# Transposed probabilities in steps of two tiles on TensorE, with new order strings and banks

## What was changed

TensorE's stream of transposes yields after two tiles, 0 and 1 or 2 and 3, where it yielded after each; so its strings have 32 letters T for a batch and no longer 64. The streams of the other engines keep one letter for each tile. All strings of the first attention and its banks are new, and so are most of those of the experts' stage; no instruction is added or removed. The core of the diff, with a part of TensorE's, VectorE's and the banks' strings:

```diff
         def turns(b):
             for hd in range(H0 * b, H0 * (b + 1)):
-                for t in range(T):
-                    turn(hd, t)
+                for half in range(2):
+                    turn(hd, 2 * half)
+                    turn(hd, 2 * half + 1)
                     yield
...
     "tensor": dict(
-        first=("JJTTJJTTSSSSAJJOOTJTSTSTJSSATTJJOOTTSJSJASSTTSJOOSJTTSSTJATJSOOTTJSJASSTTSJOOSJTTSSTJATJSOOTTJSJ"
-               "ASSTTSJOOSJTTSSTJATJSOOTTJSJASSTTSJOOSJTTSSTJATJSOOTTJSJASSTTSJOOSJTTSSTJATJSOOTTJSJASSTTSJOOSJT"
-               "TSSTJATJSOOTTSSSJAJOOTTSTSTSSA"),
-        middle=("JJOTTOJTJTSSJAXXJSXSOTTXOTSTSJJASSTJOOTJTSSTJAJSSOTOTXXJSTSTXJASSTTXOOJJTXTSSJXAJSSOTTOXJJTTSSSS"
-               "JATTXXOOTJTXSSJAXJSSXOTTOJXSTTSJASSTTXOOJJTSTSJXAXJSSOTTOXXJTSTSXJASSTTJOOXTJTSSJAXJSSOTTOXSSXJT"
-               "TJSSAXTTJOOXTJTXSSJAXJSSOTTOJJXTTSSSSJATTXJOOTTSSSSJAJOTOTTSTSSSA"),
+        first=("JJJTJTSSSSAJJJTOOSSSTSJAJJOOTTSSSSJAJJOOSSTTSSJAJJOOTTSSSSJAJJOOSSTTSSJAJJOOTTSSSSJAJJOOSSTTSSJA"
+               "JJOOTTSSSSJAJJOOSSTTSSJAJJOOTTSSSSJAJJOOSSTTSSJAJJOOTTSSSSJAJJOOSSTTSSJAJJOOTTSSSSJAJOOSSTTSSA"),
+        middle=("JJOOTJJSTSSSAXXJJOOXTXSSTSSJAJTJOOJSTSSSJAJJJOOTTSSSSAXXJOOTXXJSTSXSASXJJOOTTSSSSXAJJOOTJXTJSSAX"
+               "SSXJXJOOXTSSTSSJAXJOOTJXTJSASSSJJXOXOSTSXTSSXAJJXOOTXJJSTSSSJAXJOOTTSSSSJAXXJOOTXJJSXTSXSSJAXJOO"
+               "TTSSSSXAJJOOTJJSTXSSSJAJTOOSSTSSA"),
...
     "vector": dict(
-        first=("IIXJTTJJTTJCCBCBCABIBIIJJITXCJTTCTBBCIIBCJBAITITJXJCBTTCIBJIJCACBBTITCJICBBIJTTICCBBIIATTJJCBTTC"
...
+        first=("IIJTTJTCCTJBCBCXBBIIIAJITJTJCXCBTTCBCBBIIIJAIXJJTTCTTCBCBCBBIIIJAIJJCCTTTTBCBCBBIIIJAIJJTTCTTCB"
...
     "banks": dict(
         begin="012345",
-        first=("012345023140253140253124053140253140325410235410235410243150243510423510423510452130452310542310"
...
+        first=("012345034120413520412305413025413025341025341025341025341025134025134025134025134025413025413025"
...
```

More of the change, by code:

```diff
@@ L133 @@
     "tensor": dict(
-        first=("JJTTJJTTSSSSAJJOOTJTSTSTJSSATTJJOOTTSJSJASSTTSJOOSJTTSSTJATJSOOTTJSJASSTTSJOOSJTTSSTJATJSOOTTJSJ"
-               "ASSTTSJOOSJTTSSTJATJSOOTTJSJASSTTSJOOSJTTSSTJATJSOOTTJSJASSTTSJOOSJTTSSTJATJSOOTTJSJASSTTSJOOSJT"
-               "TSSTJATJSOOTTSSSJAJOOTTSTSTSSA"),
-        middle=("JJOTTOJTJTSSJAXXJSXSOTTXOTSTSJJASSTJOOTJTSSTJAJSSOTOTXXJSTSTXJASSTTXOOJJTXTSSJXAJSSOTTOXJJTTSSSS"
-               "JATTXXOOTJTXSSJAXJSSXOTTOJXSTTSJASSTTXOOJJTSTSJXAXJSSOTTOXXJTSTSXJASSTTJOOXTJTSSJAXJSSOTTOXSSXJT"
-               "TJSSAXTTJOOXTJTXSSJAXJSSOTTOJJXTTSSSSJATTXJOOTTSSSSJAJOTOTTSTSSSA"),
[L140 to L144, removed]
+        first=("JJJTJTSSSSAJJJTOOSSSTSJAJJOOTTSSSSJAJJOOSSTTSSJAJJOOTTSSSSJAJJOOSSTTSSJAJJOOTTSSSSJAJJOOSSTTSSJA"
[3 more added lines that the diff above has]
+               "TTSSSSXAJJOOTJJSTXSSSJAJTOOSSTSSA"),
+        last=("JJOOTJJSTSSSAJJJOOTSSTSSJXAXJXXOOTTJSSASSJJOOTJTJJASSXXSSOOJSXXSTSTSJAXJXOOTTSSXASSXJXJOOXTXJJST"
+               "XSSSAXJJOOTTSXASSSJXJXOOTXJJXTSSXSSAXJJOOTTSSXASSJJOXOXTJXJSTSXXASSJXJOOTTSSSSAXJJOOTXJJSTSSSJAJ"
+               "JOOTSSTXSSXJJATTXJOOXXASSSSXXTOOTAOO"),
+        experts_first="EEEEEXXEXXEEEEEEEEEEEEEXXEEXXEEEXEEXEEXXXXXEEXEEXEEXXXXXEEXEEXEEXXXXXEXEXEEEXEXEXXXXXXX",
+        experts_middle="EEEEEEEEEEEEEEEEEEEEXXEEEXEXEXEEEEEEEEEEEEEEXEEEXEEEEEEE",
         experts_last="EEEEEEEEEEEEEEEEEEEEEEEEEEEEEEEEEEEEEEEEEEEEEEEEE",
@@ L147 @@
     "scalar": dict(
[L148 to L158, removed]
+        first=("JTTJJTXTJWWWWWSWSAXJSJSTJTWWTTSJSSASJJWTTTTWWWSJSSASJWWJTTTTSJSSASJJWTTTTWWWSJSSASJWWJTTTTSJSSAS"
+               "JJWTTTTWWWSJSSASJWWJTTTTSJSSASJJWTTTTWWWSJSSASJWWJTTTTSJSSASJJWTTTTWWWSJSSASJWWJTTTTSJSSASJJWTTT"
+               "TWWWSJSSASJJTTTTSJSSASJJJTTTTSJSSASJTTTTSSASS"),
+        middle=("JJTTJJTTXXXXSASXSSJXJXTTXXXTTSSXXJSSAXJTTJJTTSJSASSJJJTTTTXXXXSSAXSXSJTTXXXJTTXXSSASSJJTTTTSSXXS"
+               "SAJJTTJTTJSSAXXXSJSXJXTTXTTSSJSSAJTTJXTTXJSASJSJSXTTSXTTXXSSASJJXXTTJJTTSJSSASXXJTTTTSJSSASXJTTX"
+               "XJJXTTSXXSJSSAJTTTTSXSXSASJJTTJJJTTSXJSSASJTTTTSXXXXASSS"),
+        last=("JJTTXJJTTSXSASJSJJTTXTTXXXSSJXSSAXJXXXXXTTTTXJXSSASJSJTTJTTJXXXXAJXXSSSJSXXXTTTSTSJSXXSAJTTTTXXS"
+               "SASJSXJXTTXXJJTTXXSSASSJJTTTTXXSASJSSJXTTXXJJXTTXXSSASSJJTTTTXSSXAJSSJXTTJXXJTTXXSXSAJSSJTTTTSSA"
+               "SSXXJJTTXJJTTXXXXSJSSASJJTTTTSSXXSJSJTTTTAXXJXAXSSSSTTTTA"),
+        experts_first=("EEEEEXXXXEEXXEEEXXXXXXEEXEEEEEEEXXXXEEEXXEEEXXXEXXEEEEEXXXXXXEXXEEEEEXXXXXXEXXEXXXXXEXEEEXXEEEEX"
+               "XXXXXXXXXXXX"),
         experts_middle="EEEEEEEEEEEEEEEXXEEXXXEEEEEEEEEEXEEEEEE",
@@ L177 @@
-        experts_middle="EEEEEEEEEEEEEEEEEEEEEEEEEXXEXEEXXXEXEEEEEEEEEEEEEEXEEEEEEEEE",
+        first=("IIJTTJJTCCTJBCBCXBBIIIAJITJTJCXCBTTCBCBBIIIJAIXJJTTCTTCBCBCBBIIIJAIJJCCTTTTBCBCBBIIIJAIJJTTCTTCB"
+               "CBCBBIIIJAIJJCCTTTTBCBCBBIIIJAIJJTTCTTCBCBCBBIIIJAIJJCCTTTTBCBCBBIIIJAIJJTTCTTCBCBCBBIIIJAIJJCCT"
+               "TTTBCBCBBIIIJAIJJTTCTTCBCBCBBIIIJAIJJCCTTTTBCBCBBIIIJAIJJTTCTTCBCBCBBIIIJAIJJCCTTTTBCBCBBIIIJAIJ"
+               "JJTTTTCCBCBCBBIIIJAIJCCTTTTBCBCBBAIIII"),
+        middle=("JJFFTXXXTXJTTJCCBCBCBBIIAIIJJTTCCBBTCTCBBIIIJIAJTTJCXJTTCBCBXCBXBIXIXIXIXAXJJJTTTTCCBCBCBBAXIIIX"
+               "IJTJTXXJTTCCBCBBIICABIXXIXJJXTTTCTCBCBCBBIIIIAJJTTXJTTCJCBBIIACXCBBXIJIXJXXTCTCBTTCBCBBIIIJIXAXX"
+               "JXTTJTTCJBICACBCBBIJIJIXXCTBTCIXTTCBCBBIXIAIJJXXTTXXXXJCJTTCBCBCBBIIIJAIJTTTCTCBCBCBBIIIJAXIXJTT"
+               "XJCJBXTCTCBCBBIIIXJIAXXXXJXTTTTCCBCBCBBIIIAIJJTTJCJBJTTCCBCBBIIIXJAIJTTXCXTTCBCBCBBAIIII"),
@@ new lines @@
+        last=("JJFFTXXXXTJTTJCCBCBCBBIIIAJIJJTCTCBBTTCCBBIIIJIAJTTTTCJCBBICIBCABXIXJXIXTXXTXXTTJJJCACBXCBCBXBII"
+               "IJIJXCCTTBCTBTXCBBIIIJIAXXJXTXTTTCCBBIICACBBXIJIXJXTTXXXJCJTTCBCBCBBIIIAIXXJXJXTTTTCBICACBCBBIXI"
+               "JIJXTTXJJXTCTCBCBCBBIXIXIAIXJXXJXTTTTCCBBIICACBBJIIJXXTTXJCJTTCBBXIXIXCACBBJIXIXXJXTTTTCCBCBCBBA"
+               "IIIIJJTTXXXJCJTTCBCBCBBIJIIAIJJTCTCBBTCCBTBIIJIIXXJTTTTAXJXXXCCBCBCBBIIIAIXTXTTTAFF"),
+        experts_first=("XXXXEEEEEEEEEEEEEEXXXXEXXXXEEEEEEXXEXEXEEEEXXXXEEEXXXXXEXEEXXXXEEEXXXXXEXEEXXXXXXXXEEEXXEXXXXEEE"
+               "EEXXXXXXXXXXX"),
@@ L178 @@
+        experts_middle="EEEEEEEEEEEEEEEEEEEEEEEXEEXEXEEXXXEXEEEEEEEEEEEEEEEEEXEEEEEE",
         experts_last="EEEEEEEEEEEEEEEEEEEEEEEEEEEEEEEEEEEEEEEEEEEEEEEEEEEE",
@@ L180 @@
     "gpsimd": dict(
[L181 to L188, removed]
+        first=("XXBNNWWWWWWNNNBNWWBNNNNWWWWBNNNNWWBNNNNWWWWBNNNNWWBNNNNWWWWBNNNNWWBNNNNWWWWBNNNNWWBNNNNWWWWBNNNN"
+               "WWBNNNNWWWWBNNNNBNNNNBNNNNNNNN"),
+        middle=("BXBNNNNXNNNNXBBNNNNXBNNNNXXXNNXBNNXBNNNNXNNXXBNNXXBNNNNXXNBNNNXXXNBNNNXXXBNNNNXBNNNXNXXXXBNNNNXX"
+               "BNNNNBNNNNXXNNNN"),
+        last=("BXXNNNNXBBNNNNXXNNBNNXBNNNNXXXBNNNNXXNNBXNNXXXXXNNNNBXNBNNNXXXXXBNNNNXXNNBNNXXXXNXNXNBNBNNNNXXXB"
+               "NNNNNNNNNNNNX"),
+        experts_first="EXEEEEEXEXEEEEXEEEEXXEXEEEXEXEXXXXXEEXEXEXXXXXEXXXXXEXXEEXEXEXXX",
+        experts_middle="EEEEEEEEEEEEEEEXEE",
         experts_last="EEEEEEEEEEEEEEEEE",
@@ L191 @@
     "sync": dict(
-        first="TTWWWWWWWWWWWWWWWWWWWWWWWWWWWWWWWWWWWWWVWQWWQVO",
-        middle="QTTQOVQQOVQQOVQQOVQQOVQQOVQQOVQQVOX",
-        last="XQTQOXVXQQOVQQOVQQOVQQOVQQOVQQOXX",
+        first="TTWWWWWWWWWWWWWWWWWWWWWWWWWWWWWWWWWWWWWVWWWQQVO",
+        middle="QTTQOVQQOVQQOVQQOVQQOVQQOVQQOVQQOVX",
+        last="XQTQOVXXQQOVQQOVQQOVQQOVQQOVQQOXX",
         experts_first="EEEEEEEEEEEEEEXX",
@@ L200 @@
         begin="012345",
-        first=("012345023140253140253124053140253140325410235410235410243150243510423510423510452130452310542310"
[L202 to L211, removed]
+        first=("012345034120413520412305413025413025341025341025341025341025134025134025134025134025413025413025"
+               "413025413025341025341025341025341025134025134025134025134025413025413025413025413025413025413025"),
+        middle=("435102435103524103254103254103524103524013524031520315203152041352043054123504125034120534120534"
+               "102531402531402534210534210354201354021530421530421534021354012354012350412350412350421350421350"
+               "4215304152304152301452301452301452310245310245310"),
+        last=("435102435103524103524105324105231405231402534012341250321502134251034251035142350124350124530124"
+               "530214350124350124031524031542035142035142054321054352140352140325140325104235104231504231054231"
+               "05423105423150423150423105420532140321450325035241"),
+        experts_first="3052413052413052413052413052410352410352410354210354210354213054213021302514302514302514",
+        experts_middle="514302514302514302513402514302514302514",
+        experts_last="40521340521340521340521340521340",
     ),
```

## The computation

```python
q = (resid_pre @ Wq.T).reshape(b, s, H, DH)          # likewise k and v; H = 16, DH = 128
scores = jnp.einsum('bqhd,bkhd->bhqk', q, k) / math.sqrt(DH)
scores = jnp.clip(scores, -1024.0, 1024.0)
scores = scores + _alibi_mask(H, s, s)[None]
attn = jax.nn.softmax(scores, axis=-1)
z = jnp.einsum('bhqk,bkhd->bqhd', attn, v)
out = jnp.einsum('bqhd,ohd->bqo', z, Wo.reshape(d, H, DH))
...
x = _layernorm(x + _L0_attn_ref(x, ...))
x = _layernorm(x + _L0_ffn_ref(x, ...))
x = _layernorm(x + _L1_attn_ref(x, ...))
x = _layernorm(x + _L1_ffn_ref(x, ...))
```

## Where the time went without the edit

| | before |
|---|---|
| median of 3 runs | 2344.05 us (2343.41 to 2347.44) |
| the profiled execution's own time | 2342.2 us |
| its span in the profile | 2340.4 us |
| TensorE (PE) busy | 2252.3 us, 96% |
| VectorE (DVE) busy | 1663.6 us, 71% |
| ScalarE (ACT) busy | 1193.6 us, 51% |
| GpSimd (POOL) busy | 964.6 us, 41% |
| PE idle before transposes of probabilities (L520) | 18.7 us |

### Its profile

How to read it: one execution, slowest core, us unless ns; L and a number is a source line. 1 busy time by engine, 2 the same in 40 slices (tenths; PEclk the granted TensorE clock), 3 DMA queues, 4 the chain that set the end, 5 groups by cost and what they waited for, 6 DMA issues and landing times. The chain is left out here.

```text
span 2340.4 us, 45894 instructions
## 1 busy us (share of the span) xinstructions
PE 2252.3 (96%) x15712; PEld 2011.6 (86%) x15712; DVE 1663.6 (71%) x4318; ACT 1193.6 (51%) x2980; POOL 964.6 (41%) x1275
## 2 busy tenths in 40 slices
PE   7999999999999999999999999999896999999998
PEld 6888888889888888988898888898775888888887
DVE  5777777777787787777777777777664665556554
ACT  5666555655655565566556656655542222222222
POOL 5554334433343343434334433444473334343443
PEclk9999999999999999999999999999997999999999
DMA  6443223222322232232223223222110000000000
GB/s 216 149 163 110 81 82 100 91 82 77 107 81 90 73 110 81 84 116 73 81 74 118 82 75 119 90 82 73 42 55 19 19 19 19 1 19 19 19 10 10
DMA packets 64787, 176.08 MB, mean 75 GB/s; under 512 B 6832, under 2 KB 25904, under 8 KB 64432
## 3 DMA queue, kind: packets, MB, share of 16 engines
q1 hardware_dynamic: 64560, 173.14, 22.5%
HBM read 147.95 MB, written 25.17 MB: 74 GB/s over the span
## 5 line engine op out<-in xcount | busy, mean ns | idle before, releaser
L804 ACT ACTIVATE fused_arena<-fused_bank 128x512 fp32r<-128x512 f32 (+3 forms) x1024 | 502.5, 516 | 437.7 <-PE fused_bank L495 155.4
L1089 DVE TENSOR_TENSOR fused_arena<-fused_bank,fused_arena 128x512 fp32r<-128x512 f32 (+3 forms) x896 | 490.6, 570 | 124.0 <-ACT fused_arena L804 118.1
L1464 POOL TENSOR_SCALAR fused_probs<-fused_probs,fused_exp_inverse 128x128 f32<-128x128 f32 (+3 forms) x512 | 295.0, 583 | 434.0 <-DVE fused_exp_inverse L1135 427.4
L495 PE MATMUL fused_bank<-fused_arena 128*128 128x512 f32 x1536 | 402.6, 401 | 16.1 <-DVE fused_arena L1096 8.0
L844 ACT ACTIVATE fused_probs<-fused_probs,fused_lowest 128x128 f32<-128x128 f32 (+3 forms) x512 | 285.6, 559 | 127.3 <-DVE fused_lowest L1129 124.2
L495 PEld LDWEIGHTS fused_bank<-fused_arena 128*128 128x128 f32 x1536 | 276.1, 190 | 72.1 <-issue 13.1
L512 PE MATMUL fused_bank<-fused_arena 128*128 128x128 f32 (+3 forms) x1536 | 306.9, 331 | 3.5 <-DVE fused_arena L1089 1.5
L1119 DVE TENSOR_SCALAR fused_probs<-fused_bank 128x128 f32<-128x128 f32 (+3 forms) x512 | 240.1, 484 | 79.2 <-PE fused_bank L512 77.0
L531 PEld LDWEIGHTS fused_bank<-fused_arena 128*128 128x128 f32 x1536 | 245.6, 189 | 29.3 <-DVE fused_arena L1089 4.8
L531 PE MATMUL fused_bank<-fused_arena 128*128 128x512 f32 (+3 forms) x1536 | 262.2, 320 | 1.5 <-DVE fused_arena L1089 1.5
L1129 DVE CUSTOM_DVE_ANT_0 fused_probs<-fused_probs,fused_bias 128x128 f32<-128x128 f32 (+3 forms) x512 | 249.4, 503 | 9.2 <-issue 4.0
(11 more groups left out here) (180 smaller groups left out, 3294.6 us busy)
## 6 DMA issues: line engine op xcount, KB each, us to landing
fused_arena<-w_qk_split SPq DMA_DIRECT2D x112, 512.0 KB, 3.3
fused_arena<-w_v_split SPq DMA_DIRECT2D x56, 512.0 KB, 3.3
fused_arena<-w_o_split SPq DMA_DIRECT2D x56, 512.0 KB, 3.4
fused_masked_scores<-in_w_heads SPq DMA_DIRECT2D x16, 512.0 KB, 4.1
w_qk_split<-fused_arena SPq DMA_DIRECT2D x16, 512.0 KB, 5.0
fused_xt_raw<-in_x_t SPq DMA_DIRECT2D x8, 512.0 KB, 5.8
w_v_split<-fused_arena SPq DMA_DIRECT2D x8, 512.0 KB, 5.8
w_o_split<-fused_arena SPq DMA_DIRECT2D x8, 512.0 KB, 6.5
```

The source lines that it names most:

```text
L495: last = pe.matmul(target[:], weight[:, p[0], at:at + DH], xt[p[1]][:, c], start=(n == 0), stop=(n == 3 * KC - 1))
L804: act.activation(dst, src, ACT.Copy, scale=scale).then_inc(unit_high, 1)
L1089: last = dve.tensor_tensor(dst, src, high_part, ALU.subtract)
L1464: pool.tensor_scalar(p, p, exp_inverse[:, c:c + 1], 1.0, ALU.mult, ALU.mult).then_inc(probs_ready, 1)
```

## A guess before measuring

The prediction took TensorE to bound the kernel in the first attention. About 4 us of idle time and 6 us for fewer breaks, nothing for the experts' stage, made 10 us: 2344 - 10 = 2334 us, range 2310 to 2354 us.

## On the chip

Faster: a run takes 1.6% less time than it did.

The kernel after takes 2308.69 us (median of 5 runs, 2304.37 to 2309.38), the kernel before in the same comparison 2345.04 us. The ratio is 0.9841, with a 95% interval of 0.9827 to 0.9854: 36 us less. The prediction forecast 10 us less.

What follows compares the result with a forecast made beforehand.

Steps and rivals of the forecast that it cites:

- about 4 us: First attention, TensorE: the part of 31 us of idle time that the new order was expected to take back.
- 31 us: TensorE's idle time in the first attention from 200 to 1660 us, reckoned at 4.2 us for each 200.
- a different order moves waits rather than ending them: TensorE's waits in the attention: few and long, some only moved by a new order, so about 4 us back.
- The other term: TensorE's strings in the first attention: 306 fewer breaks between runs of one letter save 6 us, a third of 18.
- The 0.06 us for a break: Output projection split by a transpose, 1.67 us against 1.61 unsplit; 18 us for 306 breaks as an upper estimate.
- The rival: Attention's two-tile steps: a tenth of 256 wait 0.8 us more for GpSimd, 20 us, near 2354 us; slower given 0.20.

## Afterwards

### Why the prediction was right in its sign and wrong in its size

TensorE bounds the attention stage. That was right: from 1200 to 1400 us it was busy for 195.77 us of 200 before and for 198.77 after, VectorE for 153 and 158.

The main cause of the 36 us is idle time of TensorE. In the two profiles, which lie 33.5 us apart, it falls by 25.9 us (88.1 to 62.2). In a middle batch at full clock the busy time is 204.6 us before and 204.4 after, the idle time falls from 4.2 to 1.2 us, and the batch from 208.9 to 205.7 us; the six middle batches give 19.5 us in all. Another 10.6 us come from the first batch. About 6 us of these are one wait: VectorE's string had it wait for the last load of the start before it emptied a bank that TensorE needed. With that one letter moved alone, in the old order, the kernel took 2341.6 us, 6.1 us less (3.5 to 8.4). The last 3.6 us lie behind the middle batches and were not followed.

The step that failed most is the size of the idle time that the new order gives back: "about 4 us" out of 31 us that the prediction found from 200 to 1660 us. From 200 to 1600 us, where both kernels are still in the attention, the idle time in seven windows of 200 us fell from 27.4 to 9.1 us, so the term measured 18 us, and in a middle batch it fell by seven tenths (4.2 to 1.2). Over the whole span it gave back 26 us of 88. The prediction held that a different order moves waits rather than ending them. That is what happened when one engine's string was changed in two places: with three waits of the old order mended on VectorE alone the kernel took 2344.5 us, 2 us less with an interval that reaches zero, as scores and transposes then waited where projections had. The change replaced the strings of all engines and the banks together, and the string of the middle batches runs six times. There most of the waits ended; which of the new strings that takes was not separated.

The prediction also took its 31 us of idle time from 200 us on and left out the start, where 7.2 us of idle time lay in one wait. It is in plain sight in the list of TensorE's waits. For idle time in the first batch, which ended up 10.6 us shorter, it had no term.

The other term, 6 us for 306 fewer breaks between groups of like work, was not seen, so six of the ten forecast microseconds stood on a wrong reason. The 0.06 us for a break was reckoned from the ends that a timeline gives, with one split output projection (1.67 us) against one that was whole (1.61). Whole ones of the same twelve matmuls read 1.61 us before and 1.67 us after. Counted from start to start, which leaves the ends out, whole ones took 1.43 to 1.53 us between 400 and 1400 us in the two kernels, and the split one 1.51 without its transposes. So the difference lies within their spread. A run shows what breaks cost: with the first tile of each pair moved one step ahead, so that 42 more breaks come in each middle batch, TensorE's busy time was 204.4 us, as in the kernel after. The kernel took 11 us more, mostly through waits for GpSimd. The ends in a timeline also need care: the group after such a projection starts 0.16 us before the end that its row gives. The Trainium skill, in "TensorE: Matmul & The Clock Gate", section "Step-by-step: what each phase is for", says that a matmul's drain overlaps the next one's fill. The 0.16 us has that sense, but the profile models the ends of matmuls, so no run here measures the overlap.

TensorE's busy time did fall by 7.6 us. The granted clock accounts for about 7 of them: at 0.989 of full speed 2340.4 us lose 26 us, at 0.992 2306.9 us lose 18 (the clock is given to three digits, so each is good to about 1 us). In the middle batches the clock was 1.00 in the windows shown of both kernels. The dips to the lower level lie mainly at the start and where the attention gives way to the experts, and there is one more in one middle batch of the kernel before. The twelve matmuls that open the program, the same in both, took 5.46 us before and 4.41 after. That 1 us is not owed to the new strings: in the three runs that moved transposes in them, with the same opening, these matmuls took 4.55, 5.22 and 5.46 us. The prediction had no term for the clock.

The rival, that TensorE stands still in a step of two tiles until GpSimd has normalised both, did not come about: waits of transposes for GpSimd fell from 5.7 to 1.9 us between 200 and 1660 us, and ahead of that they went only from 1.7 to 2.2. It did come in the run with the first tiles earlier, with 13.5 us. The pairing by itself is not a gain: put into the old order alone, it made the kernel 54 us slower (2400.7 us). Nor is it what the new order rests on. When the last pair of a head was moved one step later in 12 of the 16 heads of each middle batch, pairs kept, the kernel took 23 us more than after, with 18.0 us of waits in front of the attended values. So what counts is the place of the transposes between GpSimd, which must have normalised them, and the attended values, for which VectorE must have taken them out; a step to either side of the place in the new strings cost 11 to 33 us (first tile of each pair earlier 2320.0 us, last pair later 2331.9, second tile of each pair later 2342.1).

Left open is how much of the gain belongs to each engine's string and to the banks: new strings of one engine were not tried with old ones of another beyond the one letter told here.

### What to carry to other kernels

When an engine that is 98% busy runs a fixed program, list its waits by place and count how often the program repeats each. Waits of 0.3 to 1.3 us in a string that runs six times were worth 19.5 us. Look at all engines at once when mending them: in the one trial here, waits mended on one engine alone came out elsewhere. Look at the start by itself for an instruction that waits for a load ahead of work that doesn't need it: here one letter was worth 6 us. Read the cost of breaking up groups of matmuls from the engine's busy time over a whole repetition, not from the ends of single groups.

### What the runs showed of the hardware that was not expected

Breaking runs of matmuls by lone transposes cost nothing that can be seen: 42 more breaks in 205 us left TensorE's busy time at 204.4 us. That was the new order with the first tile of each pair a step earlier. With the second tile a step later instead there are 44 more breaks and 205.8 us; but with the pairs kept, the last pair of a head later and not a break more it is 205.9 us, so this excess isn't shown to be the breaks'.

Waits of TensorE can cost a second time, through its clock. With the pairing alone in the old order the granted clock was 0.98 to 0.99 in every middle batch that was read, where the kernel after has 1.00. The window of one such batch of that run:

```profile
616.30:833.10 216.80, 209.01 (x1535) 187.86 (x1534) 160.86 (x453) 123.50 (x324) 82.33 (x131) 0.98 0.26 86
```

Another middle batch of that run has its dip between 1100 and 1110 us, where the mean clock was 0.66. Three waits, of 1.25, 0.99 and 0.78 us, stand within 5 us at its start, and then twelve matmuls of attended values read 3.58 us that read 2.02 us shortly before:

```profile
1090.29 2.02 PE L531 MATMUL fused_bank<-fused_arena 128*128 128x512 f32 x12
...
1099.73 0.59 PE L512 MATMUL fused_bank<-fused_arena 128*128 128x256 f32 x3 [1.25 <-DVE fused_arena L1089]
1100.16 0.49 PE L520 MATMUL fused_bank<-fused_ident,fused_probs 128*128 128x128 f32 x3
1101.63 0.66 PE L520 MATMUL fused_bank<-fused_ident,fused_probs 128*128 128x128 f32 x4 [0.99 <-POOL fused_probs L1464]
1103.07 2.90 PE L495 MATMUL fused_bank<-fused_arena 128*128 128x512 f32 x6 [0.78 <-DVE fused_arena L1089]
1105.77 3.58 PE L531 MATMUL fused_bank<-fused_arena 128*128 128x512 f32 x12
```

Not every such wait does this. In the kernel before, a transpose's wait of 0.8 us for GpSimd and a projection's of 0.8 us for VectorE stand within 3 us in each middle batch, and the clock dipped behind them in one of the six; in the new order with the second tile of each pair later, 16.5 us of waits ahead of attended values lie spread over the middle batches (longest 1.2 us), and their windows show 1.00. What sets the two apart was not tested.
